# Third of four graph layers: order of statistics, choices, gates and normalised rows changed

### What is the reference?

```python
h = jnp.maximum(_layernorm(x, axis=-1), 0.0)
x = x + _L2_gnn_ref(h, adj, a0, a1, a2, a3, bias)

def _L2_gnn_ref(hidden, adj, a0, a1, a2, a3, bias):
    h = hidden
    def e_of(a):
        return _leaky(jnp.einsum('bid,bjd->bij', h * a[:, 0], h))
    e0, e1, e2, e3 = (e_of(a0), e_of(a1), e_of(a2), e_of(a3))
    alpha = jnp.where(adj == 1, e0, neg_inf)
    alpha = jnp.where(adj == 2, e1, alpha)
    alpha = jnp.where(adj == 3, e2, alpha)
    alpha = jnp.where(adj == 4, e3, alpha)
    alpha = jax.nn.sigmoid(alpha)
    return jnp.einsum('bij,bjd->bid', alpha, h) + bias
```

### What was edited?

On VectorE the choice of graph t-2's first tile comes ahead of the statistics of graph t. On ScalarE the normalised rows of graph t come ahead of the gate of graph t-2's third tile. Nothing else is changed.

```diff
@@ on_dve, step
             if b2:
                 dve.wait_ge(s["kinds_ready"], b2.n + 1)
+                choose(b2, 0)
             if b0:
                 dve.wait_ge(ahead["x_updated"], b0.n + 1)
                 norm.on_dve(nc, dve, x_tiles(X, b0), b0)
-            if b2:
-                choose(b2, 0)
             if b2:
                 choose(b2, 1)
@@ on_act, step
             if b2:
                 take_first(b2, 3)
-                gates(b2, 2)
             if b0:
                 if due(b0.n):
                     act.wait_ge(s["hT_psum"], b0.n)
                     act.wait_ge(s["h_ready"], b0.n)
                 norm.apply(nc, act, h_new, x_tiles(X, b0), b0, ACT.Relu).then_inc(s["h_new_ready"], 1)
+            if b2:
+                gates(b2, 2)
             if b2:
                 gates(b2, 3)
```

### What did one profiled run look like?

One profiled execution on the slowest core, in us unless ns is written; L12 is line 12 of the kernel. 1 busy time (PEld: TensorE's weight loads), 2 busy tenths in 40 slices (PEclk: granted clock), 3 DMA queues, 4 the chain that ended last, 5 costly groups with the idle time before them and its releaser, 6 DMA issues. The chain is left out here.

```text
span 1083.6 us, 20702 instructions
## 1 busy us (share of the span) xinstructions
PE 881.5 (81%) x6118; PEld 675.8 (62%) x6148; DVE 822.5 (76%) x2476; ACT 767.1 (71%) x1685; POOL 582.0 (54%) x884
## 2 busy tenths in 40 slices
PE   3698998898989986687787689898998989687775
PEld 1466665666666654466676567676776767466665
DVE  2577777777777775778886378888888887779993
ACT  1688888888888883777778466666666564588884
POOL 3115555444455434765665667777676765245543
PEclk9999999999999998699999799999999999999998
DMA  7865567666455641333331112121121210001111
GB/s 166 113 94 89 89 99 110 111 104 105 89 89 89 95 62 26 57 57 43 56 60 21 20 20 40 20 37 24 21 39 21 39 21 1 1 21 30 36 35 39
DMA packets 56895, 61.99 MB, mean 57 GB/s; under 512 B 3024, under 2 KB 43984, under 8 KB 56656
## 3 DMA queue, kind: packets, MB, share of 16 engines
q1 hardware_dynamic: 31440, 35.50, 18.4%
q0 software_dynamic: 25344, 25.17, 16.4%
HBM read 56.46 MB, written 4.19 MB: 56 GB/s over the span
## 5 line engine op out<-in xcount | busy, mean ns | idle before, releaser
L413 ACT ACTIVATE att_prob<-att_score,att_low 128x512 f32<-128x512 f32 x256 | 183.9, 720 | 59.9 <-DVE att_low L293 59.8
L505 PE MATMUL att_psT<-all_kept,att_prob 128*128 128x128 f32 x1024 | 162.4, 281 | 38.7 <-ACT att_prob L413 38.7
L505 PEld LDWEIGHTS att_psT<-all_kept,att_prob 128*128 128x128 f32 x1024 | 115.2, 141 | 104.8 <-ACT att_prob L413 82.0
L293 DVE CUSTOM_DVE_ANT_0 att_score<-att_psS,att_away 128x512 f32<-128x512 f32 x256 | 169.0, 677 | 0.2 <-issue 0.2
L1113 DVE COPY_PREDICATED kinds_chosen<-kinds_is_kind,kinds_psS 128x256 f32<-128x256 uint16 x384 | 135.3, 440 | 41.9 <-PE kinds_psS L1251 39.8
L490 PE MATMUL att_psS<-att_ks,att_qs 96*128 96x512 f32 x256 | 113.3, 474 | 9.1 <-DMA att_ks<-att_klo 8.1
L1249 PE MATMUL kinds_psS<-kinds_hhi,kinds_ahi 128*128 128x512 f32 x256 | 115.3, 450 | 2.8 <-DVE kinds_chosen L1113 1.0
L422 ACT ACTIVATE att_probT<-att_psT 128x512 f32<-128x512 f32 x192 | 112.6, 587 | 3.2 <-PE att_psT L505 1.3
L1251 PE MATMUL kinds_psS<-kinds_hhi,kinds_alo 128*128 128x512 f32 x256 | 100.6, 393 | 0.0
L852 ACT ACTIVATE gat_leaky<-gat_score,gat_wh 128x512 f32<-128x512 f32 x128 | 84.7, 714 | 22.1 <-issue 11.5
L1250 PE MATMUL kinds_psS<-kinds_hlo,kinds_ahi 128*128 128x512 f32 x256 | 99.9, 390 | 0.0
(11 more groups left out here) (135 smaller groups left out, 2181.4 us busy)
## 6 DMA issues: line engine op xcount, KB each, us to landing
all_adj<-in_adj POOLq DMA_DIRECT2D x48, 512.0 KB, 5.7
att_qs<-att_qhi SPq DMA_DIRECT2D x32, 256.0 KB, 5.6
att_ks<-att_khi SPq DMA_DIRECT2D x32, 256.0 KB, 5.5
all_x<-in_x SPq DMA_DIRECT2D x16, 256.0 KB, 6.3
att_qs<-att_qlo SPq DMA_DIRECT2D x16, 256.0 KB, 8.6
att_ks<-att_klo SPq DMA_DIRECT2D x16, 256.0 KB, 7.0
out<-all_x SPq DMA_DIRECT2D x16, 256.0 KB, 2.3
att_rows<-in_rows SPq DMA_DIRECT2D x1, 1024.0 KB, 5.1
```

The source lines that it names most:

```text
L293: nc.vector.tensor_tensor_reduce(score[:, hd, :], psS[:, hd, :], away[:, b.par, nt * NODES:(nt + 1) * NODES], 1.0, FAR, ALU.add, ALU.min, ...
L413: nc.scalar.activation(prob[:, g % 2, hd, :], score[:, hd, :], ACT.Exp, bias=low[:, g % 2, hd:hd + 1], scale=-1.0, accum_out=total[:, b.pa ...
L505: last = nc.tensor.transpose(psT[:, hd % 2, mt, :], prob[:, g % 2, hd, mt * P:(mt + 1) * P], c["ident"])
```

### How long did it take before?

| what | value |
|---|---|
| median of 3 runs | 1085.81 us |
| the profiled execution | 1085.41 us, its span 1083.6 us |
| TensorE busy | 881.5 us (81%) |
| VectorE busy | 822.5 us (76%) |
| ScalarE busy | 767.1 us (71%) |
| GpSimd busy | 582.0 us (54%) |
| 700 to 720 us: TensorE, VectorE, ScalarE, GpSimd busy | 17.39, 17.31, 13.28, 14.70 us |
| normalised rows of the third layer, first and last | 586.8 and 890.6 us |

### What was expected?

It took a ring to bound the 18.93 us step: VectorE's 10.61 us and TensorE's 8.32. The direct effect was 0; a net loss near 0.15 us on about 14 steps gave 1085.8 + 2 = 1088 us, range 1078 to 1099.

### Did it help?

Run time went up by 4.0%.

The kernel after takes 1126.82 us (median of 6 runs, 1125.6 to 1138.52) against 1086.05 us of before in the same runs: 1.0397 times as long, with a 95% interval of 1.0362 to 1.0432. The change makes it slower by about 41 us.

A forecast was written before the change was run, and what follows sets the result against it.

The forecast's parts named there:

- slower at 0.43: Chance given to the whole change making the kernel slower; faster had 0.35 and same 0.22.
- Earlier normalised rows shorten nothing: Third layer's steady step: TensorE's 1.59 us wait for the rows turns into a longer wait for the mask, 0.41 us before.
- Choosing tile 0 ahead of the statistics only swaps VectorE's work ahead of a wait, so directly it gives 0: VectorE's steady stretch: the new order only swaps work ahead of its 2.48 us wait, a direct effect of 0.
- GpSimd's chain shifts, and collides with mask and comparisons: GpSimd's norm chain and low parts start about 2.7 us later, the last ending among VectorE's mask and code comparisons.
- Mask or last kind 0.3 to 1 us late: In a steady step, if GpSimd and VectorE hold each other up, first-kind mask or last kind's products come 0.3 to 1 us late.
- a gain of 0.35 us elsewhere: VectorE's leaky passes: tile 1's freed from a GpSimd subtraction, tile 2's hit by the next, net gain 0.35 us a step.
- a net loss near 0.15 us a step: Likeliest net effect of GpSimd's moved collisions with VectorE, on about 14 third-layer steps.
- VectorE's wait of 2.48 us: VectorE's idle wait in the steady step; the swapped work was said to stay ahead of it.
- the shift: GpSimd's norm chain and the low parts behind it start later by one choice, about 2.7 us.

### Why was the prediction wrong?

It said 1088 us, 1078 to 1099, slower at 0.43. The measured time is 1126.82 us: the side was right, the size was off by a factor of about 20.

The main cause of the 41 us: on VectorE the statistics were put behind tile 0's choice, so GpSimd's chain, which begins with them, started later, and its last passes (above all the subtraction of the last low part and the bias) fell on VectorE's mask and code comparisons. The three comparisons went from 1.89 to 4.49 us, or the mask from 0.68 to 1.75. VectorE's move alone made the kernel 1134.28 us. With both moves kept, but GpSimd's low parts put ahead of its norm chain, it was 1086.47 us, equal to before, with the comparisons at 1.89 us again.

Step by step:

- **Earlier normalised rows shorten nothing: right, and nearly harmless.** With ScalarE's move alone the kernel took 1090.15 us, 0.37% more (0.22 to 0.51%). TensorE's wait of 1.59 us for the rows became a longer wait for the mask. What the step lacked is that TensorE's idle time, split before, becomes one piece. In one early step of that run it was 2.27 us, products behind it ran at half speed, and the step took 1.15 us longer. The rest of that loss is not explained.
- **Choosing tile 0 ahead of the statistics only swaps VectorE's work ahead of a wait, so directly it gives 0: right on VectorE,** and a weak guide. What the swapped work releases counted, not where it stands on its own engine.
- **GpSimd's chain shifts, and collides with mask and comparisons: the right mechanism.** In the traces the leaky pass (two SBUF inputs) and the bf16 comparisons were stretched beside GpSimd's passes, from 0.69 to as much as 2.25 us and from 1.89 to 4.49, and the predicated copies out of PSUM were not (2.08 to 2.17 us for six, wherever they fell). The Trainium skill, in "SBUF — State Buffer", section "Who interferes with whom", says that VectorE, in its two-port modes or with two SBUF inputs beside a GpSimd instruction that reads SBUF, contends with GpSimd for one port pair, and that the one to issue second fully blocks. These rows agree.
- **Mask or last kind 0.3 to 1 us late, and with a gain of 0.35 us elsewhere a net loss near 0.15 us a step: here it failed.** In a step of 20.96 us in which the clock was held, the last kind was in the range, at about 0.7 us (the way from the mask's end to tile 1's choice took 9.01 us for 8.32). But the term was set against a gain of 0.35 us on the leaky passes, and this gain was a loss of 1.34 us: tile 1's pass rose from 1.54 to 1.96 us and tile 3's from 0.87 to 1.79. I had counted GpSimd's passes at their old length and in one place. 0.69 + 1.34 us is the 2.03 us by which the steady step grew, from 18.93 to 20.96. How the 2.03 us divide changes from step to step (1.40 and 0.65 in one where the clock fell); their sum does not, and the next point says what sets it.
- **Not seen: the ring.** I took the delay of the comparisons as absorbed by VectorE's wait of 2.48 us behind them. But tile 0's choice and the statistics stand behind them too, and the statistics start GpSimd's next chain. So the shift was not 2.7 us once: GpSimd's chain started 8.56 us behind the mask's end, where it was 3.22. The chain itself (16.27 us), the rest of the comparisons (0.55), choice and statistics (4.15) close into 20.97 us. With the bias pass cut to 4 columns this ring got shorter, the step was 19.90 us, and the kernel 1101.95 us, though the low parts were the same.
- **Not seen: the clock.** Where the mask was hit, TensorE was idle for 3.23 us and then had a granted clock of 0.62 for 4 us; the way from the mask to tile 1's choice took 9.90 us instead of 8.32, and the step 22.19. In one step of the same kernel the mask was hit alike (1.75 us) and TensorE idle for longer (3.47 us), but the clock stayed at 1.00, and the turn took 18.91 us, as before the change. So the steps near 22 us need both the hit mask and the fallen clock, as far as one step can show it; in the steps near 21 us the clock changed nothing (20.98 us at 0.60 behind the mask, 20.96 at 1.00). No run sets the clock by itself. The clock fell behind gaps as short as 1.87 us (in the run with the bias pass cut) and held behind one of 3.47. The Trainium skill, in "TensorE: Matmul & The Clock Gate", section "What's actually happening", has a halved clock follow idle time; these falls came behind idle time, as it says, but not every gap of such a length brought one.

### What carries over to other kernels?

Before moving an instruction, ask what it releases on another engine, and lay that engine's shifted passes over the whole step, not only where they collided before. GpSimd's passes over SBUF belong where VectorE waits or reads PSUM; beside its passes with two SBUF inputs and its bf16 comparisons, each held the other up here. And an engine that sat idle for 4.4 us a step (and for 4.7 us after) can still become the limit, once something that it blocks stands ahead of what starts it.

### What did the hardware show that I had not expected?

- The same order settled into two patterns that kept themselves up: steps of about 21.0 us with the comparisons hit, and of 21.8 to 22.95 us with the mask hit and TensorE's clock fallen behind it. The whole change went from the second to the first at about 760 us, right behind the one step with the mask hit in which the clock held; with VectorE's move alone it stayed in the second to the end. That is why half of the change cost more (1134.28 us) than the whole (1126.82). Why the clock held in that step is open.
- Two engines with work back to back seem to take turns instruction by instruction. VectorE's three comparisons, 1.89 us together when alone, took 1.10, 1.77 and 1.78 us (4.49 together): the first lay beside the end of a GpSimd multiplication (1.53 us, 0.69 alone), the other two beside one GpSimd pass each (1.60 and 1.74 us, about 1.3 alone). With the last of these passes cut to 4 columns, the three took 3.40 us.
